# A graph layer and a Mamba2 block in one kernel: D times x by ScalarE per group, one VectorE add per chunk, and other PSUM banks for three small products

## The edit

ScalarE writes D times x of a whole group (`skipped`, one instruction of 512 columns for each half of the channels) into block rows 8 to 15 of `S_`, whose columns of the first group are no longer read then. `skip` is one addition over 256 columns instead of two multiply-adds over 128. The gates, squares and outputs read y from there. The graph weights of group 1 go to `p_diff` and do not wait for `cumT` of group 0. The outputs 4 and 5 go to `p_ip` and `p_front`, and the last sum of squares to `p_diff`. The two adjacency arrays in DRAM become one, with each piece beside its transposed piece; the transfers have the same sizes. The lists of calls of all engines but SyncE are put in another order.

```diff
+        def ys(t, first, end):
+            g = PROMPT + 2 * group_of(t)
+            a = OUT_START[t] - START[group_of(t)]
+            return S_[:, g + first:g + end, a * P:(a + OUT_SIZES[t]) * P]
...
+        def w_bank(f):
+            return p_diff if f == 1 else p_front
+        def out_bank(t):
+            return {NT - 2: p_ip, NT - 1: p_front}.get(t, p_out)
+        def ss_bank(t):
+            return p_diff if t == NT - 1 else p_e
...
 # ScalarE
+            def skipped(p, j):
+                act.wait_ge(silu_done[1 + j], p + 1)
+                a_.activation(S_[:, PROMPT + 2 * p + j, 0:SIZES[p] * P], xs[:, j, tokens(p)], ACT.Copy,
+                              scale=dcol[:, j:j + 1]).then_inc(dx_done[j], 1)
...
 # VectorE, skip(h, c)
                 dve.wait_ge(mid_mm, n + 1)
                 for j in range(2):
-                    xc = xs[:, j, n * P:(n + 1) * P]
-                    ins = v_.scalar_tensor_tensor(xc, xc, dcol[:, j:j + 1], p_y[:, j * P:(j + 1) * P],
-                                                  ALU.mult, ALU.add)
-                ins.then_inc(yst_done, 1)
+                    dve.wait_ge(dx_done[j], h + 1)
+                yc = S_[:, PROMPT + 2 * h:PROMPT + 2 * h + 2, c * P:(c + 1) * P]
+                v_.tensor_tensor(yc, p_y[:, 0:2 * P].rearrange("p (j l) -> p j l", j=2), yc, ALU.add).then_inc(yst_done, 1)
...
 # TensorE, gnn_weights(f)
-                wait(pe, cumT_done, f)
+                if f != 1:
+                    wait(pe, cumT_done, f)
...
-                    ins = t_.matmul(p_front[:, c * P:(c + 1) * P], gT[:, n * P:(n + 1) * P], w_gnn[:, :],
+                    ins = t_.matmul(w_bank(f)[:, c * P:(c + 1) * P], gT[:, n * P:(n + 1) * P], w_gnn[:, :],
                                     start=True, stop=True)
 # normed(f)
                 pe.wait_ge(xn_done, f + 1)
+                if f == 1:
+                    pe.wait_ge(cumT_done, 1)
 # decay_l(h, c)
                 wait(pe, l_exp, n)
+                if n == 0:
+                    pe.wait_ge(gnn_done, 2)
 # squares(t)
-                wait(pe, ss_done, t)
+                if t < NT - 1:
+                    wait(pe, ss_done, t)
+                else:
+                    pe.wait_ge(l_exp, KT)
 # output(t)
-                wait(pe, out_done, t)
+                if t < NT - 2:
+                    wait(pe, out_done, t)
 # the end of TensorE's list
             squares(4)
+            squares(5)
             output(4)
-            squares(5)
             output(5)
 # VectorE's list, the gap between the first two groups
-            conv_tap(0, 0, 1)
-            conv_tap(0, 0, 0)
             gnn(1)
             residual(1)
             stats2(1)
+            conv_tap(0, 0, 1)
             aggr2(1)
```

More of the change, by code:

```diff
@@ L56, with places @@
 PIECE_MAX = max(b - a for _, a, b in PIECES_T) * P
[L59 to L63, removed]
+def places():
+    at, end = [], 0
+    for (_, a, b), (_, at_a, at_b) in zip(PIECES, PIECES_T):
+        mid = end + (b - a) * P * P
+        at.append((end, mid, mid + (at_b - at_a) * P * P))
+        end = at[-1][2]
     return at
-PIECE_AT, PIECE_T_AT = places(PIECES), places(PIECES_T)
+PIECE_AT = places()
 EARLY = {"W_out_t": DI, "W_lin": F, "norm_w": 2}
@@ L251, in gnn_mamba @@
         ce_done, xdd_done = sem("ce_done"), sem("xdd_done")
+        dx_done = [sem(f"dx_done{j}") for j in range(2)]
         xdt_done, m_done, yst_done = sem("xdt_done"), sem("m_done"), sem("yst_done")
@@ L626, in _ @@
             mirrored(8)
+            relu(10)
             mirrored(9)
-            relu(10)
-            relu(11)
             mirrored(10)
             mirrored(11)
+            relu(11)
             mirrored(12)
             mirrored(13)
+            mirrored(14)
             relu(12)
-            mirrored(14)
             mirrored(15)
@@ L639, in _ @@
             mirrored(16)
-            mirrored(17)
             relu(15)
             relu(16)
+            mirrored(17)
+            relu(17)
             mirrored(18)
             mirrored(19)
-            relu(17)
             mirrored(20)
             mirrored(21)
+            relu(18)
             mirrored(22)
             mirrored(23)
-            relu(18)
-            table(ACT.Exp, 5)
             mirrored(24)
+            table(ACT.Exp, 7)
+            relu(19)
             mirrored(25)
             mirrored(26)
-            relu(19)
             mirrored(27)
@@ L664, in _ @@
             mirrored(31)
+            relu(23)
             mirrored(32)
             mirrored(33)
-            relu(23)
+            mirrored(34)
             relu(24)
-            mirrored(34)
             relu(25)
             mirrored(35)
+            a_exp()
+            table(ACT.Exp, 3)
             graph_product(0)
@@ L719, in _ @@
             cum_t(2)
+            exp_e(1, 0)
+            skipped(1, 0)
+            skipped(1, 1)
+            square(0, 0)
+            square(0, 1)
             exp_e(1, 1)
-            square(0, 0)
             exp_l(1, 2)
-            square(0, 1)
             tap3(2, 2)
@@ L1010, in mean_square @@
                 wait(dve, rms_done, last_of_group_before(t))
-                v_.tensor_scalar(ssm[:, first:end], p_e[:, 384 + first:384 + end], EPS, None, ALU.add).then_inc(ss_done, 1)
+                v_.tensor_scalar(ssm[:, first:end], ss_bank(t)[:, 384 + first:384 + end], EPS, None, ALU.add).then_inc(ss_done, 1)
             def result(t):
@@ L1026, in _ @@
             add(1)
+            add(2)
+            add(3)
             stats(0)
-            add(2)
             stats(1)
-            add(3)
+            degree(0)
             stats(2)
-            degree(0)
             diagonal(0)
@@ L1036, in _ @@
             add(5)
+            degree(1)
+            diagonal(1)
+            normed_x(1)
             add(6)
-            degree(1)
             add(7)
-            normed_x(1)
-            diagonal(1)
             degree(2)
+            diagonal(2)
             add(8)
             normed_x(2)
-            diagonal(2)
             add(9)
             stats(3)
+            stats(4)
+            stats(5)
             degree(3)
             normed_x(3)
+            diagonal(3)
             add(10)
-            stats(4)
-            stats(5)
-            diagonal(3)
+            stats(6)
             add(11)
+            stats(7)
+            add(12)
             degree(4)
+            stats(8)
             diagonal(4)
             normed_x(4)
-            add(12)
             add(13)
@@ L1078, in _ @@
             stats(10)
+            stats(11)
             degree(8)
-            stats(11)
             stats(12)
+            stats(13)
+            diagonal(8)
+            add(19)
             normed_x(8)
-            stats(13)
             stats(14)
-            add(19)
             stats(15)
-            diagonal(8)
             add(20)
@@ L1179, in _ @@
             aggr2(2)
-            decayed_g(0, 2)
-            conv_tap(1, 0, 1)
-            operands(0, 2)
-            shift2(2)
-            conv_tap(1, 0, 0)
-            skip(0, 1)
-            next_state(0, 1)
-            conv_tap(1, 2, 1)
+            conv_tap(1, 0, 1)
+            conv_tap(1, 2, 2)
+            conv_tap(1, 0, 0)
+            shift2(2)
+            next_state(0, 1)
+            operands(0, 3)
+            skip(0, 1)
+            decayed_g(0, 2)
             conv_tap(1, 1, 2)
-            operands(0, 3)
             conv_tap(1, 1, 1)
+            conv_tap(1, 1, 0)
             decayed_g(0, 3)
-            steps_in(2)
-            conv_tap(1, 1, 0)
             next_state(0, 2)
             skip(0, 2)
+            steps_in(2)
+            conv_tap(1, 2, 1)
             link(2, 0)
             link(2, 1)
+            conv_tap(1, 2, 0)
             link(2, 2)
@@ L1205, in _ @@
             link(2, 8)
+            link(2, 9)
+            skip(0, 3)
+            link(2, 10)
             conv_tap(2, 0, 2)
-            link(2, 9)
-            link(2, 10)
-            conv_tap(2, 0, 1)
-            cum_part(2, 0)
-            cum_part(2, 1)
-            skip(0, 3)
-            cum_part(2, 2)
-            next_state(0, 3)
-            cum_part(2, 3)
-            operands(1, 0)
-            decayed_g(1, 0)
+            cum_part(2, 0)
+            decayed_g(1, 0)
+            cum_part(2, 1)
+            cum_part(2, 2)
+            cum_part(2, 3)
+            next_state(0, 3)
+            operands(1, 0)
+            conv_tap(2, 0, 1)
             operands(1, 1)
-            decayed_g(1, 1)
             gnn(3)
             residual(3)
-            next_state(1, 0)
             stats2(3)
@@ L1229, in _ @@
             conv_tap(2, 1, 2)
-            operands(1, 2)
             shift2(3)
             conv_tap(2, 1, 1)
+            operands(1, 2)
             next_state(1, 1)
+            conv_tap(2, 2, 1)
             skip(1, 1)
+            decayed_g(1, 2)
+            conv_tap(2, 0, 0)
+            conv_tap(2, 1, 0)
+            conv_tap(2, 2, 0)
+            skip(1, 2)
```

(158 more changed lines are left out.)

314 lines of the change are left out of this document (156 added, 158 removed).

## The computation

```python
def _L0_gnn_ref(H, W, A):
    A_norm = relu((A + A.T) * 0.5)
    d = rsqrt(sum(A_norm, axis=1))             # 0 where the sum is 0
    L_norm = eye(N) - d[:, None] * A_norm * d[None, :]
    return relu(L_norm @ (H @ W))

def mamba2_block(x, ...):                      # 4 heads of 64, state 64, chunks of 128 tokens
    z, xBC, dt = split(x @ W_in)
    xBC = silu(conv4(xBC) + conv_b)
    xh, B, C = split(xBC)
    dt = softplus(dt + dt_bias)
    Y_diag, states = ...                       # per chunk, from exp of cumulative sums of dt * A
    Y_off = ...                                # C times the state carried from chunk to chunk
    Y = Y_diag + Y_off + xh * D[:, None]
    Y = Y * silu(z)
    Y = Y * rsqrt(mean(Y * Y) + EPS) * norm_w
    return Y @ W_out @ W_lin + b_lin

x = x + _L0_gnn_ref(layernorm(x), W, adj)
x = x + mamba2_block(layernorm(x), ...)
```

## Where the time went without the edit

| what | value |
|---|---|
| time, median of 3 runs | 187.35 us (185.96 to 202.1) |
| time of the profiled execution | 187.35 us |
| its span on the slowest core | 185.6 us |
| spans of the eight cores | 182.9 to 185.6 us |
| busy: PE, DVE, ACT, POOL | 159.3, 132.8, 121.2, 78.0 us |
| granted clock of TensorE, mean | 0.994 to 1.000 on all cores |

### One profiled run, no edit

One profiled execution on the slowest core, in us unless ns is written; L12 is line 12 of the kernel. 1 busy time (PEld: TensorE's weight loads), 2 busy tenths in 40 slices (PEclk: granted clock), 3 DMA queues, 4 the chain that ended last, 5 costly groups with the idle time before them and its releaser, 6 DMA issues.

```text
span 185.6 us, 3484 instructions; the slowest of 8 cores (182.9 to 185.6 us)
## 1 busy us (share of the span) xinstructions
PE 159.3 (86%) x1016; PEld 100.7 (54%) x1016; DVE 132.8 (72%) x446; ACT 121.2 (65%) x313; POOL 78.0 (42%) x116
## 2 busy tenths in 40 slices
PE   0101887999999999999899999998999999899981
PEld 0000433764565564544544665756768677587871
DVE  0536546765679886525875799899999889959861
ACT  2124435977595692145599976998889894993450
POOL 7902021222062557050043326216887559279621
PEclk9999999999999999999999999999999999999998
DMA  4999999999996500000003000300001400122021
GB/s 93 262 340 303 345 319 337 338 289 303 328 330 231 177 5 0 0 0 0 0 4 85 0 4 0 85 3 0 4 0 35 111 0 4 28 60 60 0 74 45
DMA packets 11331, 21.35 MB, mean 115 GB/s; under 512 B 1200, under 2 KB 4528, under 8 KB 11312
## 3 DMA queue, kind: packets, MB, share of 16 engines
q1 hardware_dynamic: 11312, 21.12, 36.9%
HBM read 18.50 MB, written 1.05 MB: 105 GB/s over the span
## 4 chain that ended last, share of the span: by engine, by line
PE 61%; DVE 13%; DMA 13%; issue 4%; POOL 2%; ACT 2%; SPq 1%; POOLq 0%; DVEq 0%
PE bank L1345 22%; DMA work<-in_adj_t 13%; PE bank L1330 7%; PE bank L1415 6%; PE bank L1474 4%; PE bank L1484 4%; DVE graph L955 3%; PE bank L1514 3%; PE bank L1368 2%; PE bank L1381 2%; PE bank L1460 2%; PE bank L1438 1%; PE bank L1478 1%; PE bank L1440 1%; DVE graph L996 1%
## 5 line engine op out<-in xcount | busy, mean ns | idle before, releaser
L1345 PE MATMUL bank<-graph,xd 128*128 128x512 f32 x128 | 62.9, 612 | 0.7 <-DVE graph L826 0.7
L509 ACT ACTIVATE graph<-graph 128x512 f32<-128x512 f32 (+7 forms) x26 | 19.8, 763 | 22.0 <-DVE graph L801 15.3
L1345 PEld LDWEIGHTS bank<-graph,xd 128*128 128x128 f32 x128 | 22.5, 197 | 20.3 <-issue 17.2
L357 POOL TENSOR_TENSOR rsd<-deg,half 128x1 f32<-128x1 f32 x16 | 10.1, 629 | 45.6 <-DVE deg L817 45.5
L955 DVE SCALAR_TENSOR_TENSOR graph<-graph,w_late 128x512 f32<-128x512 f32 x36 | 27.3, 773 | 0.6 <-ACT graph L569 0.5
L1330 PE MATMUL bank<-ident,graph 128*128 128x128 f32 x120 | 17.7, 279 | 6.5 <-ACT graph L509 6.5
L516 ACT ACTIVATE graph<-bank 128x512 f32<-128x512 f32 (+3 forms) x36 | 18.5, 526 | 6.7 <-PE bank L1330 6.7
L1330 PEld LDWEIGHTS bank<-ident,graph 128*128 128x128 f32 x120 | 14.2, 142 | 16.1 <-ACT graph L509 9.9
L1415 PE MATMUL bank<-xnT,w_late 128*128 128x512 f32 x40 | 21.2, 616 | 0.0
L390 POOL TENSOR_TENSOR graph<-Ex,graph 128x256 f32<-128x256 f32 x16 | 12.3, 773 | 18.2 <-ACT Ex L587 11.3
L798 DVE TENSOR_TENSOR graph<-graph,work 128x768 f32<-128x768 f32 (+6 forms) x15 | 12.1, 807 | 10.6 <-DMA work<-in_adj_t 10.6
(11 more groups left out here) (119 smaller groups left out, 333.3 us busy)
## 6 DMA issues: line engine op xcount, KB each, us to landing
graph<-in_adj SPq DMA_DIRECT2D x5, 448.0 KB, 12.1
work<-in_adj_t SPq DMA_DIRECT2D x5, 384.0 KB, 15.4
graph<-in_adj SPq DMA_DIRECT2D x5, 384.0 KB, 15.2
work<-in_adj_t SPq DMA_DIRECT2D x7, 256.0 KB, 12.5
work<-in_adj_t SPq DMA_DIRECT2D x4, 448.0 KB, 11.2
work<-in_adj_t SPq DMA_DIRECT2D x5, 320.0 KB, 14.6
graph<-in_adj SPq DMA_DIRECT2D x5, 320.0 KB, 15.1
graph<-in_adj SPq DMA_DIRECT2D x6, 256.0 KB, 6.4
```

Of the source, the lines that this page charges most:

```text
L509: a_.activation(cols, cols, ACT.Relu, accum_out=rsp[:, j, slot:slot + 1]).then_inc(relu_done, 1)
L1345: ins = t_.matmul(p_lap[q][:, :], xd[:, k, :], S_[:, k, q * LT:(q + 1) * LT], start=(k == 0), stop=(k == KT - 1))
```

## Timing with the edit

The kernel now needs 0.73% less time.

The changed kernel took 185.16 us (median of 13 runs, 184.23 to 185.93) against 186.55 us of the kernel before on the same chip. The ratio is 0.9927, with a 95% interval of 0.9904 to 0.9950: a gain of 1.4 us, where 3.9 us had been forecast.

The account below looks back on a forecast made before the run. The prediction took VectorE as what is short from 100 us to the end, with ScalarE 85 to 89% busy. It summed 187.35 - 2.2 - 0.7 - 1.0 = 183.45, said 183.4 us, range 180.5 to 186.9.

Parts of the forecast that it names:

- three gains: Whole kernel: 2.2 us from the cheaper skip, 0.7 from group 1's graph weights, 1.0 from banks at the end.
- the reordering of the engines' instruction lists: All stages: the new lists of calls can add to the gain or take from it; no size was given.
- the merged DRAM array: Loading stage: it moves the same bytes, so it was given nothing.
- the cheaper skip: Scan, VectorE: 0.27 us less per chunk, 4.3 us over 16 chunks, about half reaching the end: 2.2 us.
- The graph weights of group 1 in their own bank: Before the scan: relu about 1.9 us earlier, but TensorE's leftover products still have to run, so 0.7 us counted.
- The last banks: Tail: last sum of squares and output no longer wait for the piece before; about 1.0 us goes.
- ScalarE's price: From 100 us on: 8 more ScalarE instructions, 0.5 us each, 4 us; there is room, but some delay a needed exponential.
- the discount of a half: Scan: only about half of VectorE's 4.3 us saving was expected to reach the end, 2.2 us.
- The way to the other side: From 100 us on: ScalarE work and new order hold back exponentials, 4 us against 3.9 saved, some lost overlap: 188.5 us.

## Review

### Why the prediction was wrong

The prediction gave 183.4 us, 3.95 us less than the 187.35 us that it started from; the measured gain is 1.4 us. It named three gains and counted the reordering of the engines' instruction lists and the merged DRAM array as zero.

The step that failed is the last one, that the three gains could be taken off the time of the kernel before, with nothing put down for the new order of the instruction lists. The gains exist in the changed kernel. Taken back one at a time, in the traces, the cheaper skip is worth 2.1 us and the early graph weights 1.8 us (medians of eight cores), and the separate banks at the end 1.4 us (on the two cores with the shortest tails); by the times they are 1.1, 1.6 and 2.1 us. But what they stand on is slower than the kernel before. With the new lists of calls and all the old functions the kernel took 190.9 us, ratio 1.0219, and the last result came 3.2 us later in the trace (2.9 us by the six cores whose clock was full or nearly so). The three gains, with 0.6 us of earlier load from the one DRAM array, make 5.9 us; that less 3.2 us gives 2.7, and 2.55 us is what the typical core gained. **The main cause of the small gain is that more than half of what the new functions save, 3.2 us of 5.9, only repays what the new instruction order costs.** The scan of 16 chunks shows it: 69.12 us before, 71.3 us in the new order with the old skip, 69.03 us in the new order with the new skip. The tail shows it too: 3.72 us before, 4.97 us in the new order with the old functions, 3.74 us now.

The old order as it was run did not serve either. The new functions in the old lists, with only the moves that they need, ran at ratio 1.0154, and the skip change alone at 1.0250. In that last run two products of ScalarE, 1.32 us together, stood ahead of an exponential in the old list, the exponentials of that chunk started 1.14 us later, and one chunk later the scan had lost 2.2 us. An engine that is 85% busy over 20 us may have no room at a given place of a fixed list. Both runs had the products at the same places of the old list, so whether a better placing would give the gain in the old order is not shown. Of the 3.2 us that the new order costs the old functions, 1.3 us lie in the tail and are the old banks' waits: with the new banks and the old skip the tail was 3.56 us. What costs the 2.2 us in the scan stays open.

Point by point:

- The cheaper skip, forecast at 2.2 us by taking half of 4.3. VectorE's saving was mis-sized: two instructions of 339 ns were added up to 0.68 us, but they overlap and occupied 0.60 us, so 16 chunks saved 2.9 us (9.6 less 6.7), not 4.3. The new addition, put at 0.41 us, took 0.418. In the new order 2.1 us of the 2.9 reached the end of a typical core. So the 2.2 us came out nearly right, but by two errors that cancelled: too large a saving and too large a discount. In the old order, with the products where they were put, the last result came 3.9 us later than in the kernel before (185.89 against 182.03).
- ScalarE's price, forecast as 4 us of work, 0.5 us each, that would hold back some exponentials and so eat part of the saving. The work was 5.7 us, 725 ns each. In the new order it costs nothing that shows: with D left out and the eight products gone the ratio was 0.9916 against 0.9927, and the scan no shorter. In the old order two of the products stood where one chunk came 2.2 us later. So the discount of a half was right in neither case.
- The graph weights of group 1 in their own bank, forecast at 0.7 us because leftover products would take back most of 1.9 us. The relu did start 1.8 us earlier against the last cumulative part, 0.28 us after its start instead of 2.09. The term was mis-sized: with the wait put back VectorE sat idle for 1.91 us, the first chunk's skip came 1.3 us later and the last result 1.8 us later. The leftover products took back nothing of it by the end.
- The last banks, forecast at 1.0 us, which was to go from 0.70 and 1.61 us between the last two powers of GpSimd. The 0.70 us are the first power itself; only the 1.61 us lie between. The banks were worth 1.4 us against the same order, and the tail as a whole still did not get shorter (3.74 us, 3.72 before), as TensorE's own work now fills it.
- The merged DRAM array, counted as zero because it moves the same bytes. That was wrong. Put into the kernel before alone it took 186.06 us, ratio 0.9967 (0.9931 to 1.0003), the last adjacency piece landed at 61.45 us instead of 62.66, and the last result came at 180.85 us instead of 182.03. The whole chain after the load moved with it.
- The new order in the loading stage, counted as zero too, gained 1.1 us with two arrays and 0.6 us with one. With two arrays and a landing at the old time, the new order ended the additions at 68.66 us against 69.76, and with one array at 68.06 against 68.61.
- The way to the other side was named, ScalarE's products and the new order holding back exponentials, at 188.5 us. It did not come about in the changed kernel, but each half of it did by itself: the new order with the old functions took 190.9 us, and the skip change alone in the old order 192.21 us.

One more part of the gap is TensorE's clock. The median core gained 2.55 us in the trace, the time 1.4 us, since the time is that of the slowest core. Over all executions the median core's span went from 183.6 to 181.6 us, by 2.0 us, and the slowest core's from 184.9 to 183.4 us, by 1.5 us. In 12 of the 13 executions of the changed kernel at least one core had a mean granted clock below 0.993; in the kernel before this was so in 17 of 43. In the profiled execution of the changed kernel it was core 2. Windows of the changed kernel on that core; the columns are the stretch, the busy us (instructions) of PE, PEld, DVE, ACT and POOL, then PE's granted clock, DMA share and GB/s:

```profile
150.00:152.00 2.00, 1.12 (x6) 0.44 (x5) 2.00 (x6) 1.35 (x3) 1.40 (x3) 1.00 0.00 0
152.00:154.00 2.00, 2.00 (x24) 1.56 (x23) 2.00 (x6) 0.85 (x5) 0.04 (x1) 0.91 0.03 8
154.00:156.00 2.00, 2.00 (x16) 1.28 (x15) 1.92 (x5) 1.89 (x5) 2.00 (x2) 0.50 0.00 0
156.00:158.00 2.00, 2.00 (x11) 1.46 (x10) 1.38 (x4) 1.14 (x4) 1.28 (x2) 0.74 0.01 4
158.00:160.00 2.00, 2.00 (x27) 1.40 (x26) 1.37 (x4) 1.64 (x2) 1.20 (x2) 1.00 0.00 0
```

TensorE stood idle for 0.88 us in the first of these windows, and then its clock was at half, 1.2 instead of 2.4 GHz, from the second window into the fourth. That core's scan took 70.91 us where the median is 69.03. The Trainium skill's page "TensorE: Matmul & The Clock Gate", Part 1, says that the array's clock is switched between these two rates by how busy it has been; the rows agree. Seven of the eight cores had such a gap there, 0.67 to 0.89 us, while TensorE waited for VectorE's cumulative parts, and only core 2's clock fell after it; in the kernel before no gap between 145 and 158 us is longer than 0.3 us. What brings the stretches about more often stays open. The new order is not enough for it: with the new order and the old skip the gap is there too, 0.73 us, but 2 of 6 executions had a core below 0.993, and with the skip change alone in the old order all four had.

### What to carry to other kernels

Where every engine runs a fixed list and two of them are about 90% busy, the worth of a cheaper instruction can hold for one order only: measure the new function in the old order and the new order with the old function before adding gains to the old time. Take what a pair of instructions costs from the time that the pair occupies, not from twice the mean of one. And put the time at which the load ends into the sum whenever a layout in DRAM or the order of the loading stage changes, since the chain behind it shifts with it.

### What was not expected of the hardware

- The same transfers, with the same bytes and sizes, ended 1.1 to 2.1 us earlier on the same chip (over all, 61.10 to 61.69 us in seven executions, 62.54 to 63.17 in three) when each piece and its transposed piece lay side by side in one DRAM array instead of in two arrays. The lead is there early: in the kernel before the 20th transfer was issued at 11.63 us, and with one array at 11.66 us, and they landed at 27.54 and 26.34 us. Why is open.
- One short stretch at half of TensorE's clock, after an idle gap of 0.88 us, cost a core about 1.9 us (70.91 less 69.03) in a scan where VectorE and ScalarE are over 90% busy. The scans of the cores that it fell on with D left out and with the weights of group 1 waiting were 1.6 us above their medians (70.98 and 70.93, against 69.37 and 69.34). Cores 0 and 6 had gaps as long (0.89 and 0.88 us) without it. It falls on one core or another and sets the time of all eight.
